# Masks on other engines, and new orders, in a two-layer attention and expert kernel on eight cores

## The chip, the cores and the metric

The program runs on one Trainium2 chip with 8 cores. The batch of 16 sequences is divided, two sequences to a core; every core holds all weights and none talks to another. The metric is the device time in microseconds of the slowest core. Three runs of the kernel before gave 221.09, 221.26 and 221.67 us, a median of 221.26 us.

## The reference, cut to what matters

Two layers, each on `x` of 16 x 256 x 256 in float32. Both have a causal attention with 16 heads of 16 channels beside a feed-forward part. Layer 0's feed-forward weights are 4-bit indices into a table `lut` of 16 values; layer 1's are eight experts of 176 channels, of which the two with the largest gate are weighted in, and one shared expert of 352.

```
def _L0_attn_ref(x, W_qkv, W_proj):
    attn = einsum('bhqd,bhkd->bhqk', q, k) * SCALE
    attn = where(tril, attn, -inf);  probs = softmax(attn)
    return einsum('bhqk,bhkd->bhqd', probs, v) @ W_proj.T
def _L0_ffn_ref(x, lut, gate_idx, up_idx, down_idx):
    h = silu(x @ lut[gate_idx].T) * (x @ lut[up_idx].T)
    return h @ lut[down_idx].T
def _L1_ffn_ref(x, gate_w, w1, w2, w3, sw1, sw2, sw3):
    comb = weights of the two best experts of 8, 0 for the others
    h = silu(einsum('nc,eic->eni', xf, w1)) * einsum('nc,eic->eni', xf, w2)
    y = einsum('enc,ne->nc', einsum('eni,eci->enc', h, w3), comb)
    return y + (silu(xf @ sw1.T) * (xf @ sw2.T)) @ sw3.T
xn = layernorm(x);  x = x + attn0(xn) + ffn0(xn)
xn = layernorm(x);  x = x + attn1(xn) + ffn1(xn)
```

## The kernel before, in words

A core's two sequences give four passes: rounds 0 and 1 are layer 0 of the two sequences, rounds 2 and 3 are layer 1 of the same. Each engine runs a list of steps written out by hand as a table, `ORDERS`; a step is a token such as `ST:0:3` (kind, round, number), each engine loops over its own list, and semaphores tie the lists together. An engine never takes a step before the one ahead of it in its list.

**Products in float32.** A float32 operand is split into a high and a low part, and `three()` (L565 to L567) makes three matmuls of one product. So each weight, and each activation that is multiplied, is copied by ScalarE (the high part; `HI`, `WHI`, `H`) and subtracted from the original by VectorE or GpSimd (the low part; `LO`, `WLO`, `H`).

**Layer 0's weights.** The indices arrive in four chunks (`IDX`). VectorE masks out the four bits of each index (`BIT`, L871), ScalarE makes eight candidate arrays `values` from bit 0 with the table (`VALUE`, L776; it needs `lutd`, the table's differences, which VectorE makes in `DIFF` once `lut` has landed, L864), and VectorE picks among them with seven predicated copies a chunk, 28 in all (`SELECT`, L879). Then ScalarE makes the high part (`WHI`), GpSimd the low one (`WLO`, L1046), and TensorE can take gate and up products (`G`) and down products (`D`) of the tiles that lie in the chunk. Tiles 4 and 5 of layer 0 need the last chunk.

**Attention.** `QK` and `V` are the projections, `STK` (24 DMAs a round, each issued by SyncE) stacks high and low parts of q and k in `stk`. `MAX` forms the scores of two heads in PSUM and `MXM` adds the causal mask to them by two bfloat16 matmuls of 128x256 against an identity (L636); VectorE reduces the maximum of each row (L983, L984). `NM` turns the maxima and DMAs put them into `stk` as a further row. `ST` forms the transposed scores less the maximum (L655), and ScalarE exponentiates them into `prob` (L828). In layer 0 a step `STM` adds the causal mask to the transposed scores ahead of the exponential, again by two bfloat16 matmuls of 128x256 (L664). In layer 1 there is no `STM`: after the exponential GpSimd sets the diagonal block's upper part of `prob` to zero with a select (`ST` in GpSimd's list, L1079). `PV` multiplies with the values (L681, L684), `TR`, `OT` and `PROJ` finish. `MAX`, `ST` and most others write into one of two PSUM pairs, `paira` and `pairb`, in turn, so a step waits until the one two before it is read out.

**Expert weights of layer 1.** `LT` finds the two best gates and forms `comb` (on VectorE, twice, at columns 0 and 32). `CT` transposes it on TensorE; ScalarE copies the rows out (L811, L812), VectorE makes the low part of a copy, and `CB` (L616) multiplies by a 0/1 matrix `esel` loaded by GpSimd to spread the weights of the three tiles in which the experts' last 48 channels lie together; ScalarE copies that to `combB` (L817). The other eight tiles' weights go to DRAM (`KEEP`) and come back repeated over all partitions by one DMA of 1 MB a round (`SPREAD`, L554). GpSimd multiplies each hidden tile by its weights (`G` in GpSimd's list, L1089).

**Filling.** `WARM` is eight matmuls of zeros into a part of `pv` that nobody reads.

The lines that the steps of the prediction touch are L525 and L479 to L494 (loads), L864 to L887, L983 and L984 (VectorE), L627, L636, L655, L664, L681 and L616 (TensorE), L1046, L1059 and L1079 (GpSimd).

```
                    pool.affine_select(out=diag, in_=diag, compare_op=ALU.is_ge, fill=0.0, base=0,
                                       pattern=[[0, 4], [1, P]], channel_multiplier=-1).then_inc(masked, 1)
```

## Time and profile before

| | |
|---|---|
| median of 3 runs | 221.26 us |
| the profiled execution, its own time | 221.16 us |
| its span, slowest core (core 0) | 219.2 us |
| spans of the 8 cores | 216.0 to 219.2 us |
| TensorE busy, share of the span | 191.8 us, 87% |
| VectorE | 159.5 us, 73% |
| ScalarE | 131.1 us, 60% |
| GpSimd | 95.2 us, 43% |

A span runs from a core's first instruction to its last; 1.96 us of the profiled execution's own time lie around it. Names in the profile: PE is TensorE (PEld its weight load), DVE VectorE, ACT ScalarE, POOL GpSimd, SP SyncE. A matmul's end is modelled and the next begins before it, so the start of one and the start of the next tell what it takes of the engine. PEclk is the granted share of TensorE's clock of 2.4 GHz.

### The profile page before, as it was taken

Reading aid. Unit: us, or ns where it says so; the run is one execution under the profiler, and the core shown is the slowest. Engines: PE = TensorE matmul, PEld = TensorE weight load, DVE = VectorE, ACT = ScalarE, POOL = GpSimd, SP = SyncE. Lnnn points to the kernel's source line nnn. Section 1 sums busy time; section 2 is a strip of 40 time slices with the busy share of each in tenths; the row PEclk is TensorE's granted clock in tenths of the full one; section 3 lists DMA queues with packets and bytes.
Section 4 is the critical chain, followed back from the end, with each engine's and each line's share of the span. In section 5 each row is a group of like instructions: output and inputs, shape, how many; then the busy total and the mean of one; then the engine's idle time right before and its main releaser. Section 6 shows DMA issues by size and latency. Waiting matters only on the chain.

```text
span 219.2 us, 4589 instructions; the slowest of 8 cores (216.0 to 219.2 us)
## 1 busy us (share of the span) xinstructions
PE 191.8 (87%) x1706; PEld 164.8 (75%) x1706; DVE 159.5 (73%) x314; ACT 131.1 (60%) x224; POOL 95.2 (43%) x97
## 2 busy tenths in 40 slices
PE   0376399998999999989998999899999999999993
PEld 0366387685588977779997778778869988889993
DVE  2389998999999998367599654986387674544663
ACT  0699981988998857856637512537623635654040
POOL 5104014310441337363964995674981144343220
PEclk9999757999999999999999999999999999999999
DMA  4860456602653001999503576002653005000001
GB/s 107 245 217 0 67 95 104 171 4 38 106 88 62 4 0 13 252 263 320 168 21 54 91 240 142 7 3 43 103 95 56 3 2 194 2 0 3 28 20 48
DMA packets 10276, 19.05 MB, mean 87 GB/s; under 512 B 2560, under 2 KB 3984, under 8 KB 10000
## 3 DMA queue, kind: packets, MB, share of 16 engines
q1 hardware_dynamic: 10176, 18.68, 35.9%
q8 instruction: 13, 0.21, 0.4%
q0 software_dynamic: 80, 0.10, 0.2%
q14 instruction: 7, 0.06, 0.1%
HBM read 11.87 MB, written 0.54 MB: 57 GB/s over the span
## 4 chain that ended last, share of the span: by engine, by line
PE 51%; DVE 18%; issue 4%; ACT 2%; SPq 2%; DMA 1%; POOL 1%; DVEq 0%
PE gu L565 5%; PE gu L566 5%; PE gu L567 5%; PE acc L565 4%; DVE values L879 4%; PE pv L681 4%; PE acc L567 3%; PE acc L566 3%; DVE mx L984 3%; PE pairb L655 3%; PE paira L655 2%; PE paira L627 2%; SPq L502 2%; DVE mx L983 2%; PE pv L684 1%
## 5 line engine op out<-in xcount | busy, mean ns | idle before, releaser
L879 DVE COPY_PREDICATED values<-bits,values 128x1024 f32<-128x1024 uint16 (+1 forms) x28 | 38.0, 1387 | 1.5 <-ACT values L776 1.0
L565 PE MATMUL gu<-xT,wG 128*128 128x256 f32 x112 | 32.6, 291 | 0.1
L566 PE MATMUL gu<-xT,wG 128*128 128x256 f32 x112 | 31.6, 282 | 0.0
L567 PE MATMUL gu<-xT,wG 128*128 128x256 f32 x112 | 31.5, 281 | 0.0
L1059 POOL TENSOR_TENSOR hs<-hb,hs 128x256 fp32r<-128x256 f32 (+1 forms) x18 | 16.2, 903 | 30.4 <-ACT hs L855 30.3
L855 ACT CAST hs<-hb 128x256 fp32r<-128x256 f32 (+1 forms) x40 | 16.1, 406 | 19.5 <-POOL hb L1089 9.5
L1089 POOL TENSOR_TENSOR hb<-hb,combB 128x256 f32<-128x256 f32 x22 | 16.5, 754 | 23.2 <-DVE hb L1022 22.3
L1027 DVE TENSOR_TENSOR hs<-hb,hs 128x256 fp32r<-128x256 f32 x22 | 11.5, 528 | 18.2 <-ACT hs L855 18.2
L1015 DVE SCALAR_TENSOR_TENSOR th<-th,gu 128x256 f32<-128x256 f32 (+1 forms) x40 | 16.5, 413 | 10.4 <-ACT th L846 10.2
L776 ACT ACTIVATE values<-bits,lut,lutd 128x1024 f32<-128x1024 uint16 x16 | 18.7, 1231 | 7.1 <-DVE bits L871 5.4
L565 PEld LDWEIGHTS gu<-xT,wG 128*128 128x128 f32 x112 | 21.1, 188 | 1.2 <-DVE hb L1022 0.6
L846 ACT ACTIVATE th<-gu 128x256 f32<-128x256 f32 (+1 forms) x40 | 15.2, 382 | 11.4 <-PE gu L567 11.3
L566 PEld LDWEIGHTS gu<-xT,wG 128*128 128x128 f32 x112 | 21.1, 188 | 0.0
L567 PEld LDWEIGHTS gu<-xT,wG 128*128 128x128 f32 x112 | 21.1, 188 | 0.0
L776 ACT ACTIVATE values<-bit0b,lut,lutd 128x1024 f32<-128x1024 uint16 (+1 forms) x16 | 20.6, 1332 | 0.0
L1053 POOL TENSOR_TENSOR wG<-rawG,wG 128x1024 fp32r<-128x1024 f32 x7 | 16.7, 2385 | 4.0 <-ACT wG L766 4.0
L1046 POOL TENSOR_TENSOR wA<-values,wA 128x1024 fp32r<-128x1024 f32 (+1 forms) x3 | 7.4, 2451 | 25.2 <-ACT wA L781 25.0
L828 ACT ACTIVATE prob<-pairb 128x768 f32<-128x768 f32 x17 | 13.8, 811 | 7.0 <-PE pairb L655 3.6
L1022 DVE SCALAR_TENSOR_TENSOR hb<-th,gu 128x256 f32<-128x256 f32 (+1 forms) x40 | 16.8, 421 | 1.4
L565 PE MATMUL acc<-wA,hs 128*128 128x256 f32 x56 | 16.8, 301 | 1.0 <-POOL hs L1059 0.4
L711 PE MATMUL paira<-ident,xn 128*128 128x128 f32 x12 | 2.8, 380 | 14.9 <-DVE xn L937 14.9
L567 PE MATMUL acc<-wA,hs 128*128 128x256 f32 x56 | 15.7, 280 | 0.0
(192 smaller groups left out, 579.3 us busy)
## 6 DMA issues: line engine op xcount, KB each, us to landing
stk<-split SPq DMA_DIRECT2D x96, 64.0 KB, 2.4
rawG<-w_lin SPq DMA_DIRECT2D x7, 512.0 KB, 11.4
rawA<-w_lin SPq DMA_DIRECT2D x8, 256.0 KB, 5.1
combB<-comb_kept SPq DMA_DIRECT2D x2, 1024.0 KB, 6.6
rawQ<-w_lin SPq DMA_DIRECT2D x1, 776.0 KB, 4.5
idx<-idx SPq DMA_DIRECT2D x3, 256.0 KB, 7.0
rawB<-w_lin SPq DMA_DIRECT2D x1, 768.0 KB, 8.7
xt<-x_in SPq DMA_DIRECT2D x2, 256.0 KB, 5.0
```

The costliest lines, as they stand in the source:

```text
L565: pe.matmul(out, lhs(0), rhs(0), start=start, stop=False, **more)
L566: pe.matmul(out, lhs(0), rhs(1), start=False, stop=False, **more)
L567: return pe.matmul(out, lhs(1), rhs(0), start=False, stop=stop, **more)
L776: act.activation(value_of(r, j), bit_of(r, 0), ACT.Identity, scale=lutd[:, j:j + 1], bias=lut[:, 2 * j:2 * j + 1]).then_inc(value_done, 1)
L846: act.activation(th[rows, g % 2, :], gu[g % 2][rows, 0, :], ACT.Tanh, scale=0.5).then_inc(tanh_done, 1)
L855: act.copy(hs[rows, g % 3, 0, :], hb[rows, g % 2, :]).then_inc(h_hi, 1)
L879: dve.copy_predicated(value_of(r, kept), bit_of(r, bit), value_of(r, other)).then_inc(select_done, 1)
L1015: dve.scalar_tensor_tensor(th[rows, g % 2, :], th[rows, g % 2, :], 1.0, gu[g % 2][rows, 0, :], ALU.add, ALU.mult)\
L1022: dve.scalar_tensor_tensor(hb[rows, g % 2, :], th[rows, g % 2, :], 0.5, up_of(g, r, j), ALU.mult, ALU.mult).then_inc(hid_done, 1)
L1053: pool.tensor_tensor(piece(r, 1), raw_piece(r), piece(r, 0).bitcast(F32), ALU.subtract)\
L1059: pool.tensor_tensor(hs[rows, g % 3, 1, :], hb[rows, g % 2, :], hs[rows, g % 3, 0, :].bitcast(F32), ALU.subtract).then_inc(h_lo["pool"], 1)
L1089: pool.tensor_tensor(hb[:, g % 2, :], hb[:, g % 2, :], combB[:, j - TS, :], ALU.mult).then_inc(weighted, 1)
```

## The change

1. Layer 0's `STM` is gone. GpSimd's select `ST` now runs in all four rounds (16 more of them), and `PV` of layer 0 waits on it.
2. `MXM` is made of four matmuls on quarters of the array, 64 partitions by 64 columns: two of 64x(2x128) for the upper 64 rows and two of 64x(2x64) for the lower ones, in place of two of 128x(2x128).
3. `CB`, `esel` with its DMA on GpSimd's queue, the second `comb` and its low part are gone. The experts' last 48 channels are laid out in the weights so that in all three tiles 16 partitions belong to each expert; one DMA spreads the weights for these, and two DMAs of half the size each spread those of the eight other tiles.
4. `qkv0` is loaded and split as `qk0` and `v0`; ScalarE starts with an exponential of two numbers, before which its table is loaded; `WARM` waits for the `PV` steps ahead of it to be read.
5. All five tables are new. At the start SyncE issues the first indices, the table, both sequences and then the weights.

```
@@ ORDERS, SyncE
-        LOAD:qkv0 LOAD:wo0 STK:0:0 STK:0:1 STK:0:2 STK:0:3 LOAD:qkv1 NM:0:0 NM:0:1 STK:1:0 STK:1:1 STK:1:2 STK:1:3
+        IDX:0 LUT XL:0 XL:1 LOAD:qk0 MASKS IDENT IDX:1 LOAD:v0 IDX:2 IDX:3 LOAD:qkv1 STK:0:0 STK:0:1 STK:0:2 STK:0:3
...
@@ SyncE
+                    if j == 0:
+                        sp.wait_ge(comb_in_dram, 16 * (r - B + 1))
+                        sp.wait_ge(qk_lo, 1)
+                    done = TS + NE // 2 * (j + 1) if j < 2 else NF[1]
                     if r > B:
-                        sp.wait_ge(weighted, TE * (r - B))
-                    sp.dma_start(combB[:, 0:NE, :], comb_kept[r - B].partition_broadcast(P)).then_inc(comb_spread, 16)
+                        sp.wait_ge(weighted, TE * (r - B - 1) + done - TS)
+                    if j < 2:
+                        part = slice(NE // 2 * j, NE // 2 * (j + 1))
+                        sp.dma_start(combB[:, part, :], comb_kept[r - B, part].partition_broadcast(P))\
+                            .then_inc(comb_spread[j], 16)
+                    else:
+                        sp.dma_start(combB[:, NE, :], comb_kept[r - B].unsqueeze(1).broadcast_to([NE, EPART, S]))\
+                            .then_inc(comb_spread[j], 16)
@@ TensorE
                     pe.wait_ge(comb_cleared, 1)
+                    wait(pe, pv_out, PV_BEFORE[s])
...
-                elif kind == "CB":
...
-                    for r2 in range(2):
-                        diag = banks(("MAX", r, j))[:, r2, :].rearrange("p (a c) -> p a c", c=P)[:, 0:4:3, :]
-                        mm = pe.matmul(diag, identb[:, :], maskb[:, 0:1, :].broadcast_to([P, 2, P]), start=False,
-                                       stop=True, skip_group_check=True)
+                    for half in range(2):
+                        for r2 in range(2):
+                            rows = slice(HALF_P * r2, HALF_P * (r2 + 1))
+                            diag = banks(("MAX", r, j))[HALF_P * half:HALF_P * (half + 1), r2, :]\
+                                .rearrange("p (a c) -> p a c", c=P)[:, 0:4:3, HALF_P * half:]
+                            mm = pe.matmul(diag, eyeb[rows, :], maskb[rows, 0:HALF_P * (2 - half)].unsqueeze(1)
+                                           .broadcast_to([HALF_P, 2, HALF_P * (2 - half)]), start=False, stop=True,
+                                           skip_group_check=True)
...
-                elif kind == "STM":
...
                 elif kind == "PV":
...
-                    if r < B:
-                        unit_read(pe, ("ST", r, 2 * j))
-                        unit_read(pe, ("ST", r, 2 * j + 1))
-                    else:
-                        pe.wait_ge(masked, NPAIR * (r - B) + 2 * j + 2)
+                    pe.wait_ge(masked, NPAIR * r + 2 * j + 2)
@@ ScalarE
+            act.wait_ge(neg_half_set, 1)
+            act.activation(rsum[:, :], negh[:, :], ACT.Exp)
...
                 elif kind == "CT":
                     unit_filled(act, s)
                     wait(act, comb_in_dram, 16 * (r - B))
-                    act.copy(comb_rows, banks(s)[0:NE, 0, 0:S]).then_inc(comb_rows_done, 1)
-                    act.copy(combT[0:40, :], banks(s)[0:40, 0, 0:S]).then_inc(comb_hi, 1)
-                elif kind == "CB":
...
+                    act.copy(comb_rows[:, :], banks(s)[0:NE, 0, 0:S]).then_inc(read_out(s), 1)
@@ GpSimd
-                    if j == TS:
-                        pool.wait_ge(comb_spread, 16 * (r - B + 1))
-                    elif j == TS + NE:
-                        unit_read(pool, ("CB", r, None))
-                    pool.tensor_tensor(hb[:, g % 2, :], hb[:, g % 2, :], combB[:, j - TS, :], ALU.mult).then_inc(weighted, 1)
+                    if (j - TS) % (NE // 2) == 0:
+                        pool.wait_ge(comb_spread[(j - TS) // (NE // 2)], 16 * (r - B + 1))
+                    pool.tensor_tensor(hb[:, g % 2, :], hb[:, g % 2, :], combB[:, min(j - TS, NE), :], ALU.mult).then_inc(weighted, 1)
```

**GpSimd in layer 0**, from the low part of the first chunk of layer 0's weights (`wA<-values`) to that of the last chunk. Before:

```order
L1046 TENSOR_TENSOR wA<-values,wA 128x1024
L1046 TENSOR_TENSOR wC<-values,wC 128x1024
L1046 TENSOR_TENSOR wA<-values,wA 128x1024
L1059 TENSOR_TENSOR hs<-hb,hs 128x256 x6
L1046 TENSOR_TENSOR wA<-values,wA 128x736
L1046 TENSOR_TENSOR wC<-values,wC 128x512
```

And now:

```order
L1016 TENSOR_TENSOR wC<-values,wC 128x1024
L1029 TENSOR_TENSOR hs<-hb,hs 128x256
L1049 AFFINE_SELECT prob<-prob 128x512 x6
L1016 TENSOR_TENSOR wA<-values,wA 128x1024
L1029 TENSOR_TENSOR hs<-hb,hs 128x256 x2
L1049 AFFINE_SELECT prob<-prob 128x512 x3
L1029 TENSOR_TENSOR hs<-hb,hs 128x256
L1049 AFFINE_SELECT prob<-prob 128x512
L1029 TENSOR_TENSOR hs<-hb,hs 128x256
L1016 TENSOR_TENSOR wA<-values,wA 128x736
```

Ten selects now stand ahead of the last chunk's low part, and six more behind it.

**TensorE, the transposed scores of round 0** (`stk` into a pair is `ST`, `maskb,identb` is `STM`, `prob,vaug` is `PV`). Before:

```order
L655 MATMUL pairb<-stk 128x256 x4
L664 MATMUL pairb<-maskb,identb 128x256 x2
L655 MATMUL paira<-stk 128x256 x4
L664 MATMUL paira<-maskb,identb 128x256 x2
L681 MATMUL pv<-prob,vaug 32x256 x4
L684 MATMUL pv<-prob,vaug 32x128 x4
```

And now:

```order
L649 MATMUL pairb<-stk 128x256 x4
L649 MATMUL paira<-stk 128x256 x4
L649 MATMUL pairb<-stk 128x256 x4
L649 MATMUL paira<-stk 128x256 x4
L663 MATMUL pv<-prob,vaug 32x256 x4
L666 MATMUL pv<-prob,vaug 32x128 x4
```

The masks between the scores are gone and four score steps stand in a row.

**VectorE at the last predicated copies of layer 0** (128x1248), with round 1's maxima (`mx`) and two gate steps (`th`, `hb`). Before:

```order
L983 TENSOR_REDUCE mx<-pairb 128x2
L984 TENSOR_REDUCE mx<-pairb 128x2
L879 COPY_PREDICATED values<-bits,values 128x1248
L1015 SCALAR_TENSOR_TENSOR th<-th,gu 128x256
L1022 SCALAR_TENSOR_TENSOR hb<-th,gu 128x256
L879 COPY_PREDICATED values<-bits,values 128x1248 x2
L988 RECIPROCAL rden<-pairb 128x32
```

And now:

```order
L956 TENSOR_REDUCE mx<-paira 128x2
L957 TENSOR_REDUCE mx<-paira 128x2
L857 COPY_PREDICATED values<-bits,values 128x1248 x2
L956 TENSOR_REDUCE mx<-paira 128x2
L957 TENSOR_REDUCE mx<-paira 128x2
L988 SCALAR_TENSOR_TENSOR th<-th,gu 128x256
L995 SCALAR_TENSOR_TENSOR hb<-th,gu 128x256
L982 TENSOR_TENSOR xt<-xt,acc 128x512
L961 RECIPROCAL rden<-pairb 128x32
```

The last maximum of round 1 and one gate step have moved from ahead of the last predicated copy to behind it.

## Rows read from the trace of the kernel before

**Rows 1.** The page, its busy tenths in 40 slices of the span

```profile
PE   0376399998999999989998999899999999999993
DVE  2389998999999998367599654986387674544663
...
POOL 5104014310441337363964995674981144343220
```

**Rows 2.** Busy time by stretch: us from:to, length, busy us (instructions) of each engine, granted clock

```profile
core 0: us, PE busy (x) PEld busy (x) DVE busy (x) ACT busy (x) POOL busy (x), PEclk, DMA share, GB/s
...
22.40:50.10 27.70, 23.27 (x168) 18.75 (x168) 26.12 (x40) 21.23 (x23) 5.55 (x2) 0.82 0.45 87
50.10:81.50 31.40, 30.31 (x307) 24.30 (x311) 30.32 (x45) 26.38 (x40) 8.44 (x6) 1.00 0.32 52
81.50:101.80 20.30, 19.08 (x198) 15.95 (x191) 12.87 (x25) 13.76 (x28) 11.63 (x12) 1.00 0.68 191
101.80:165.00 63.20, 59.00 (x518) 50.87 (x519) 45.03 (x102) 31.47 (x67) 46.26 (x42) 1.00 0.43 97
165.00:219.20 54.20, 50.67 (x474) 46.13 (x466) 31.08 (x81) 23.20 (x58) 16.64 (x24) 1.00 0.12 35
```

**Rows 3.** Timeline of VectorE, 74 to 82 us: start, length, instructions

```profile
74.87 0.43 DVE L983 TENSOR_REDUCE mx<-pairb 128x2 f32<-128x256 f32 x1
75.20 0.70 DVE L984 TENSOR_REDUCE mx<-pairb 128x2 f32<-128x512 f32 x1
75.79 1.59 DVE L879 COPY_PREDICATED values<-bits,values 128x1248 f32<-128x1248 uint16 x1
77.26 0.42 DVE L1015 SCALAR_TENSOR_TENSOR th<-th,gu 128x256 f32<-128x256 f32 x1
77.72 0.42 DVE L1022 SCALAR_TENSOR_TENSOR hb<-th,gu 128x256 f32<-128x256 f32 x1
78.06 3.38 DVE L879 COPY_PREDICATED values<-bits,values 128x1248 f32<-128x1248 uint16 x2
```

**Rows 4.** Timeline of GpSimd, 80 to 87 us; in brackets idle time and what ended it

```profile
80.22 2.45 POOL L1059 TENSOR_TENSOR hs<-hb,hs 128x256 fp32r<-128x256 f32 x2 [7.09 <-ACT hs L855]
82.87 1.78 POOL L1046 TENSOR_TENSOR wA<-values,wA 128x736 fp32r<-128x736 f32 x1 [0.20 <-ACT wC L781]
84.60 1.29 POOL L1046 TENSOR_TENSOR wC<-values,wC 128x512 fp32r<-128x512 f32 x1
86.02 0.74 POOL L1059 TENSOR_TENSOR hs<-hb,hs 128x256 fp32r<-128x256 f32 x1
```

**Rows 5.** Timeline of TensorE, the masks of the exponentials alone and in a pair

```profile
54.43 0.50 PE L655 MATMUL pairb<-stk 49*128 49x256 f32 x4
54.86 0.39 PE L664 MATMUL pairb<-maskb,identb 128*128 128x256 bf16 x2
55.19 0.50 PE L655 MATMUL paira<-stk 49*128 49x256 f32 x4
...
77.58 0.40 PE L655 MATMUL paira<-stk 49*128 49x256 f32 x4
77.91 0.39 PE L664 MATMUL pairb<-maskb,identb 128*128 128x256 bf16 x2
78.14 0.38 PE L664 MATMUL paira<-maskb,identb 128*128 128x256 bf16 x2
```

**Rows 6.** Timeline of TensorE, a mask of the maxima ahead of a product of layer 1

```profile
133.88 0.50 PE L627 MATMUL pairb<-stk 48*128 48x256 f32 x4 [0.45 <-DMA stk<-split]
134.31 0.39 PE L636 MATMUL pairb<-maskb,identb 128*128 128x256 bf16 x2
134.46 0.36 PE L565 MATMUL acc<-wA,hs 128*128 128x256 f32 x1
```

**Rows 7.** Timeline of TensorE, the spread of the expert weights in round 2

```profile
146.50 0.62 PE L616 MATMUL pairb<-combT,wB 40*128 40x256 f32 x3
147.04 0.49 PE L644 MATMUL paira<-ident,mx 128*8 128x128 f32 x3
```

**Rows 8.** The instructions of L1079, GpSimd's select in layer 1: least/median/most ns

```profile
L1079 POOL TENSOR_SCALAR_AFFINE_SELECT prob<-prob x16: 624/635/853, 140.7 to 196.6; 128x512 f32<-128x512 f32 x16
```

**Rows 9.** Timeline of VectorE, the start

```profile
3.75 0.75 DVE L927 BATCH_NORM_STATS2 stats<-xt 128x6 f32<-128x256 f32 x2 [3.75 <-DMA xt<-x_in]
...
8.03 0.17 DVE L864 TENSOR_TENSOR lutd<-lut 128x8 f32<-128x8 f32 x1 [2.81 <-DMA lut<-lut_in]
```

More of the change, by code:

```diff
@@ L30 @@
 P = 128
+HALF_P = P // 2
 S = 256
@@ L80 @@
 N_GPIECE, N_DPIECE = NF[1] // 2, NF[1] // 2
-PIECES = [("qkv0", "act", "dve"), ("wo0", "act", "dve"), ("qkv1", "act", "dve"),
+PIECES = [("qk0", "act", "dve"), ("v0", "act", "dve"), ("wo0", "act", "dve"), ("qkv1", "act", "dve"),
           ("wo1", "act", "pool")] \
@@ L197, in filled_by @@
         return ("MXM", r, j)
-    if kind == "ST" and r < B:
-        return ("STM", r, j)
     return s
@@ L205 @@
 ADDS = {r: [s for s in ORDER["dve"] if s[0] in ("YA", "YP", "YF") and s[1] == r] for r in range(R)}
+PV_BEFORE = {s: sum(t[0] == "PV" for t in ORDER["pe"][:i]) for i, s in enumerate(ORDER["pe"]) if s[0] == "WARM"}
 SUM_NTH = {step(t): n for n, t in enumerate(SUMS)}
@@ L340, in build @@
         comb = sb("comb", [P, BLK, 40])
[L341 to L343 removed]
+        comb_rows = sb("comb_rows", [NE, S])
         pair = [ctx.enter_context(nc.psum_tensor(f"pair{n}", [P, 2, 512], F32)) for n in "ab"]
@@ L368, in build @@
         masks_loaded, const_loaded, ones_set = sem("masks_loaded"), sem("const_loaded"), sem("ones_set")
-        esel_loaded, comb_cleared = sem("esel_loaded"), sem("comb_cleared")
-        comb_rows_done, comb_in_dram, comb_spread = sem("comb_rows_done"), sem("comb_in_dram"), sem("comb_spread")
+        comb_cleared = sem("comb_cleared")
+        comb_in_dram, comb_spread = sem("comb_in_dram"), [sem(f"comb_spread{n}") for n in range(3)]
         idx_loaded = [sem(f"idx_loaded{n}") for n in range(N_CHUNKS)]
@@ L579, in _ @@
                     unit_read(pe, ("X", r, None))
-                    piece_ready(pe, ("qkv0", "qkv1")[r // B])
+                    piece_ready(pe, ("qk0", "qkv1")[r // B])
                     for qk in range(2):
@@ L591, in _ @@
                     unit_read(pe, ("X", r, None))
-                    piece_ready(pe, ("qkv0", "qkv1")[r // B])
+                    piece_ready(pe, ("v0", "qkv1")[r // B])
                     wide = D + NE if kind == "VR" else D
@@ L656, in _ @@
                                            stk[rows, 1, j, kb * P:(kb + 1) * P], stk[rows, 0, j, :],
[L657 to L665 removed]
+                                           start=kb == 1, stop=True, skip_group_check=True)
                     mm.then_inc(unit_ready, 1)
@@ L800, in _ @@
                     else:
-                        wait(act, comb_done, 4 * (r - B))
+                        wait(act, comb_done, 2 * (r - B))
                         act.copy(lg[:, :, :], banks(s)[:, :, D:D + NE]).then_inc(read_out(s), 1)
@@ L1108, in gate_up, with twice @@
         return np.ascontiguousarray(w.transpose(4, 1, 3, 0, 2)).reshape(P, -1)
+    def twice(m):
+        return np.concatenate([m, m])
     def by_tile(w):
-        return np.concatenate([w[:, 0:P].reshape(NE * P, D), w[:, P:].reshape(NE * EREST, D)])
+        rest = w[:, P:].reshape(NE, TE - NE, EPART, D).transpose(1, 0, 2, 3)
+        return np.concatenate([w[:, 0:P].reshape(NE * P, D), rest.reshape(NE * EREST, D)])
     wqkv = a["L0_attn_W_qkv"]
     qkv0 = np.concatenate([wqkv[0:D][order], wqkv[D:2 * D][order], wqkv[2 * D:]]).T
-    w0_lin = np.concatenate([rows(qkv0), rows(a["L0_attn_W_proj"].T)], axis=1)
+    w0_lin = np.concatenate([rows(qkv0[:, 0:2 * D]), rows(qkv0[:, 2 * D:]), rows(a["L0_attn_W_proj"].T)], axis=1)
     gi, ui, di = a["L0_ffn_gate_idx"], a["L0_ffn_up_idx"], a["L0_ffn_down_idx"]
@@ L1149, in layout @@
         "rope_in": rope.astype(f), "ident_in": np.eye(P, dtype=f),
-        "masks_in": (np.concatenate([np.eye(P, dtype=f), mask, mask.T], axis=1).view(np.uint32) >> 16).astype(np.uint16),
-        "esel_in": esel,
+        "masks_in": (np.concatenate([twice(np.eye(HALF_P, dtype=f)), twice(mask[0:HALF_P])], axis=1)
+                     .view(np.uint32) >> 16).astype(np.uint16),
         "iota_in": np.tile(np.arange(NE, dtype=f), (P, 1)),
```

219 lines of the change are left out of this document (91 added, 128 removed).

## The prediction

> **What bounds the kernel now.** I read the page's busy tenths first [rows 1], to see who is full where. VectorE stands at 8 or 9 from slice 2 to slice 14, some 8 to 82 us, and falls to 3 and 6 right behind it; TensorE stands at 9 from slice 8 to the end; GpSimd never does for long. The table of stretches says the same in microseconds [rows 2]. From 22.4 to 81.5 us VectorE is busy 56.44 of 59.1 us (26.12 and 30.32). From 101.8 us on TensorE is busy 109.67 of 117.4 us and VectorE 76.1. So there are two bounds. In layer 0 it is VectorE's list up to the last predicated copy: that copy ends at 81.44 us [rows 3], the low part of the last chunk follows on GpSimd and ends at 85.89 us [rows 4], and only then can tiles 4 and 5 be multiplied. In layer 1 it is TensorE. An edit is worth what it takes from the list that is full where the edit stands. A saving on TensorE ahead of 81.5 us is worth little: its 53.58 busy us from 22.4 on hold modelled ends and fillers.
>
> **The sum is made against the profiled execution's own 221.16 us**, 0.10 us below the median of 221.26, so it stands for both. About 0.3% (0.7 us) is what a measurement here can tell from no change.
>
> **1. Masks of the exponentials, TensorE.** Sixteen pairs of matmuls go. A mask between scores takes 0.33 us from its start to that of the next scores (54.86 to 55.19), in a pair of masks 0.23 us (77.91 to 78.14) [rows 5]; 16 of them are 3.7 to 5.3 us. Ten stand before 81.5 us, beside VectorE's full list, and are worth nothing: what covers them is the dequantisation, and without it they would be worth some 2.3 us. Six stand in the stretch from 81.5 to 101.8 us, where TensorE is busy 19.08 of 20.30 us [rows 2]: at most 6 x 0.23 = 1.4 us. There `PV` now waits for a select, and GpSimd's list puts a weight's low part between the selects of round 1, so I take 0.3 us.
>
> **2. Masks of the exponentials, GpSimd.** Sixteen selects come, each 0.635 us on GpSimd in layer 1 [rows 8]. GpSimd is busy 8.44 of 31.4 us in the stretch to 81.5 [rows 2], so its own time is free. What isn't free is VectorE's. Two low parts on GpSimd that began at 80.22 us, in the middle of a predicated copy that ended at 81.44, took 2.45 us, where one alone takes 0.74 us [rows 3, 4]: 2.45 less 1.48 is 0.97 us of waiting, most of the rest of the copy. GpSimd waits for VectorE's predicated copy. Whether the copy waits for GpSimd no row shows. Ten selects stand ahead of the last copy: by the one end the copies lose nothing, by the other 10 x 0.635 = 6.4 us. The first six fall among the five copies of the third chunk that stand nearly in a row; I give five of those half the price (1.6 us) and the other five 0.08 us each, as between them VectorE reduces maxima out of PSUM and the select has room: **+2.0 us**, nearer to the free end. Behind a select waits `PV`, and behind `PV` ScalarE's list with its candidate arrays and TensorE's next maxima. GpSimd, busy 8.44 of 31.4 us, keeps up with one select an exponential; I put nothing on it.
> The Trainium skill, SBUF — State Buffer, section "Who interferes with whom", speaks against the change: a VectorE instruction with two SBUF inputs and a GpSimd instruction that reads SBUF exclude each other, and whichever issues first holds the port to its end. The trace agrees for one direction, with the 0.97 us above. By that rule in both directions it would be the 6.4 us, and the time 4.4 us above my sum; it is the first rival.
>
> **3. Steps moved behind the last predicated copy.** VectorE's last maximum of round 1 (74.87 to 75.79, 0.92 us) and one gate step (77.26 to 78.06, 0.80 us) [rows 3] now stand behind it. The list ahead of it is shorter by **1.7 us**. They return later, where VectorE is busy 12.87 of 20.3 us [rows 2], so nothing is paid back. For the two to be needed late, the scores of round 1 come late too; TensorE has other products there.
>
> **4. The start and the first maxima.** Before, VectorE waited 2.81 us for the table, though the first sequence was there at 3.75 us [rows 9]. Now the table goes out second and the sequence third, so the sequence may land behind the table. If nothing else were gained or lost, the start would be up to 2.8 us better, or up to 8.03 less 3.75 = 4.3 us worse for the first normalisation. `qk0` alone is smaller than `qkv0`, but its low part now waits behind five more steps in VectorE's list. I take 0 for the start. `V:0` moves ahead of the stacked rows' arrival and makes room for the first maxima; between 22.4 and 50.1 us VectorE is idle 27.70 less 26.12 = 1.58 us, with TensorE's clock at 0.82 [rows 2]. Half of that: **-0.8 us**. With `WARM` gone ahead of the first projection the clock there may stay low longer, inside this term's doubt. SyncE's queue gets two small loads among the stacked rows; they take an issue each and their data is needed late.
>
> **5. Masks of the maxima.** Four matmuls on quarters. Four matmuls of the scores on halves of the array, 256 columns each, take 0.33 us (77.58 to 77.91), where 4 x 256 columns at 2.4 GHz would be 0.43; two masks on the whole array take 0.23 us [rows 5]. So halves overlap. Alone between other shapes the scores take 0.43 us (54.43 to 54.86): 0.10 us is the price of changing the shape [rows 5]. If quarters overlap too, a mask takes some 0.11 us less; but a mask ahead of a product on the whole array cost 0.15 us and no change of shape [rows 6], and now it costs one. I counted the changes of shape in TensorE's list: 49 before and 61 now in layer 1. So in layer 1: 16 x -0.11 + 12 x 0.10 = **-0.6 us**, with bounds of -1.8 (changes free) and +2.9 (no overlap: 768 columns, 0.32 us, so +0.11 instead of -0.11, and the changes). In layer 0 it stands beside VectorE: nothing.
>
> **6. Expert weights.** `CB` took 0.54 us (146.50 to 147.04) [rows 7], twice, in TensorE's full stretch: **-1.1 us**. The copies on ScalarE and the small steps on VectorE and GpSimd's load stand beside it: nothing. The three smaller DMAs land the first half earlier than 1 MB did; that helps GpSimd, which isn't full: nothing. Four more `WARM` at the layers' border stand where TensorE waits for the rotated q and k; nothing, if they do not outlast the wait.
>
> **7. The new orders as such** can't be priced from rows. TensorE's 4.2 idle us from 101.8 to 165 [rows 2] are what an order could win there, and a bad order could lose as much. I take 0 and put 2 us either way into the range.
>
> Sum: -1.7 - 0.8 + 2.0 (to 81.5 us) - 0.3 (to 101.8 us) - 0.6 - 1.1 (layer 1) = -2.5; 221.2 - 2.5 = 218.7. I call it **218.8**.
>
> **The rivals.**
> - *The port excludes both ways.* Every select ahead of the last copy costs VectorE its 0.635 us. For it: GpSimd's waiting in [rows 4]. Against it: much of VectorE's time in the stretch goes to steps out of PSUM. 6.4 in place of 2.0: **223.2**, slower. It decides from 0.45 us a select, where the 2.5 gained outside are eaten (2.5 + 2.0 = 4.5 over ten).
> - *Selects are free and TensorE gets all its room.* No copy waits (-2.0) and the six late masks count in full (-1.0): **215.8**.
> - *The start is late.* The table's small load holds the first sequence, the stacked rows and all maxima come 2 us later: **220.8**, about no change.
> - *Quarters don't overlap.* The mask then reads 0.32 us in place of 0.21: 16 x 0.22 = 3.5 more in layer 1: **222.3**. The Trainium skill, TensorEngine Tiling (Array Packing), section "Key Properties", says that tiles run in parallel and that a change of the tiling drains the array. The trace shows the first for halves and the second as 0.10 us [rows 5]; quarters no row shows.
>
> **How the numbers follow.** Forecast 0.42 (its own range 217.3 to 220.5), port 0.15, free selects 0.19, late start 0.14, no overlap 0.10. Faster: 0.38 of the forecast, 0.19, and 0.06 of the others: 0.63. Within 0.3%: 0.04 of the forecast and 0.08 of late start and overlap: 0.12. Slower: 0.15 + 0.10: 0.25. The range reaches from below the free selects, 215.0, to the port, 223.3; some 0.18 is left outside.
>
> **What the profile after would show.** The last predicated copy (L857) should end near 81 us, 0.5 earlier; at 77 selects were free, at 85 the port rival is right, and single copies will be longer than 1.6 us. The first normalisation after 7 us, and first maxima later than 33 us, speak for the late start. A quarter mask should take 0.1 us of TensorE and the product behind it 0.1 more; 0.3 says no overlap. From the first transpose of layer 1 to the end was 117.4 us; it should be 115.8. If TensorE is idle over 5 us there, the order is at fault, and my sum is wrong at step 7.

## The result, and the profile after

The changed kernel takes **224.53 us** (median of 4 runs, 224.12 to 225.17), against 221.22 for the kernel before on the same chip: 1.0149 of it, with an interval of 1.012 to 1.0177. It is slower by 3.3 us, above my forecast of 218.8 and outside its range. The profiled execution took 224.12 us, its slowest core (core 2) 222.4. Some executions of these kernels fall into a slower state, in which one die's cores run at a lower granted clock, and the medians, ratios and core counts here leave those out.

The page after, its busy tenths, with TensorE's granted clock in the last row:

```profile
PE   0055598678589999989899899999989999999993
...
DVE  1799999869997999537859758689956395463673
...
POOL 5310040067831476984486787579673332664140
PEclk9999589889956999999999999999999999999999
```

Beside [rows 1], VectorE's full stretch lasts a slice longer and TensorE has weaker slices from 6 to 11 (the first slice is 0). New to me is the last row. The kernel before shows there:

```profile
PEclk9999757999999999999999999999999999999999
```

Before, TensorE fell to 1.2 GHz only early, on this core from 25 to 35 us. After, core 2 falls again at 43 to 47 us and at 60 to 70 us. I cut all eight cores of both profiled executions at four instructions of VectorE: the low part of round 0's q and k (`QK:0`), that of round 1's (`QK:1`), the end of the last predicated copy, and the first step behind it that multiplies layer 1's q and k with the rotary table ("layer 1's split"). The medians of the eight cores, in us:

| | start to QK:0 | to QK:1 | to the last copy | to layer 1's split | to the end |
|---|---|---|---|---|---|
| before | 21.2 | 26.7 | 32.6 | 28.4 | 109.3 |
| after | 21.3 | 26.8 | 36.6 | 30.6 | 106.1 |
| difference | +0.1 | +0.1 | **+4.0** | **+2.2** | **-3.2** |

So layer 1 won more than I forecast, and layer 0 lost twice that. The third stretch on core 2 of after, cut where the clock fell and rose (columns as in [rows 2]):

```profile
48.58:60.50 11.92, 8.06 (x88) 5.56 (x86) 11.55 (x12) 10.85 (x16) 8.88 (x8) 0.99 0.43 70
60.50:70.00 9.50, 8.53 (x56) 5.51 (x56) 8.37 (x13) 4.82 (x7) 2.85 (x2) 0.50 0.32 69
70.00:85.58 15.58, 15.43 (x147) 13.34 (x146) 14.65 (x19) 9.98 (x16) 8.14 (x7) 0.99 0.17 27
```

and on core 0 of before:

```profile
48.88:60.50 11.62, 10.72 (x119) 6.46 (x118) 10.85 (x14) 10.63 (x16) 2.38 (x1) 1.00 0.43 70
60.50:70.00 9.50, 9.15 (x92) 8.01 (x94) 9.39 (x17) 8.77 (x14) 2.98 (x3) 1.00 0.51 84
```

TensorE issued 88 matmuls in the first piece in place of 119 and was busy 8.06 of 11.92 us; then it was granted 0.50, got 56 through in 9.5 us in place of 92, and ScalarE (4.82 us busy in place of 8.77) and VectorE went short. VectorE has a loss of its own, seen in its timeline and GpSimd's on core 2 of after:

```profile
50.94 0.74 DVE L849 TENSOR_SCALAR bits<-idx 128x1024 uint16<-128x1024 uint16 x2
51.60 1.76 DVE L857 COPY_PREDICATED values<-bits,values 128x1024 f32<-128x1024 uint16 x1
53.26 0.89 DVE L849 TENSOR_SCALAR bit0b<-idx 128x1248 uint16<-128x1248 uint16 x1
54.08 5.03 DVE L857 COPY_PREDICATED values<-bits,values 128x1024 f32<-128x1024 uint16 x3
...
60.75 2.60 DVE L849 TENSOR_SCALAR bits<-idx 128x1248 uint16<-128x1248 uint16 x2
...
82.02 3.56 DVE L857 COPY_PREDICATED values<-bits,values 128x1248 f32<-128x1248 uint16 x2
```

```profile
51.39 4.90 POOL L1049 TENSOR_SCALAR_AFFINE_SELECT prob<-prob 128x512 f32<-128x512 f32 x4 [1.74 <-ACT prob L806]
56.53 3.03 POOL L1049 TENSOR_SCALAR_AFFINE_SELECT prob<-prob 128x512 f32<-128x512 f32 x2 [0.24 <-ACT prob L806]
60.27 2.35 POOL L1016 TENSOR_TENSOR wA<-values,wA 128x1024 fp32r<-128x1024 f32 x1 [0.71 <-ACT wA L766]
```

Six selects take 7.9 us in place of 6 x 0.635 [rows 8]: they wait for copies. A copy under them takes 1.76 us where the same form took 1.32 at 49.72: it waits for a select. And two steps of bits take 2.60 us, one of them 2.21, under the low part on GpSimd at 60.27: it is held until that low part ends, and I call this the hold. It stands on seven of the eight cores of after and on none of before. The last copy ends at 85.58 us, 81.44 before [rows 3].

### The profile page after: what moved, and what is told of

Read it like the earlier page. It is cut to its first block, busy times and chain, and to the rows that moved or that the text cites. A ratio compares the mean times of both kernels' runs of the same rounds, so it can differ in the third digit from the quotient of the medians.

```text
span 222.4 us, 4671 instructions; the slowest of 8 cores (219.3 to 222.4 us)
## 1 busy us (share of the span) xinstructions
PE 188.5 (85%) x1732; PEld 161.4 (73%) x1732; DVE 165.4 (74%) x309; ACT 129.3 (58%) x222; POOL 110.7 (50%) x112
## 4 chain that ended last, share of the span: by engine, by line
PE 48%; DVE 14%; DMA 4%; issue 4%; ACT 3%; SPq 3%; DVEq 0%; ACTq 0%
PE gu L564 7%; DVE values L857 6%; PE gu L565 6%; PE gu L566 5%; PE acc L564 4%; PE acc L565 3%; PE acc L566 3%; DMA rawG<-w_lin 2%; PE pv L663 2%; PE pairb L649 2%; DMA stk<-split 2%; DVE bits L849 1%; SPq L481 1%; PE paira L617 1%; PE paira L564 1%
## 5 line engine op out<-in xcount | busy, mean ns | idle before, releaser
L857 DVE COPY_PREDICATED values<-bits,values 128x1024 f32<-128x1024 uint16 (+1 forms) x28 | 40.0, 1451 | 0.8
L1049 POOL TENSOR_SCALAR_AFFINE_SELECT prob<-prob 128x512 f32<-128x512 f32 x32 | 27.6, 872 | 17.1 <-ACT prob L806 17.0
L1029 POOL TENSOR_TENSOR hs<-hb,hs 128x256 fp32r<-128x256 f32 (+1 forms) x18 | 15.6, 868 | 19.5 <-ACT hs L833 19.4
L1057 POOL TENSOR_TENSOR hb<-hb,combB 128x256 f32<-128x256 f32 x22 | 17.1, 781 | 15.8 <-DVE hb L995 13.4
L1000 DVE TENSOR_TENSOR hs<-hb,hs 128x256 fp32r<-128x256 f32 x22 | 13.9, 633 | 13.1 <-ACT hs L833 13.0
L806 ACT ACTIVATE prob<-pairb 128x768 f32<-128x768 f32 x18 | 14.6, 811 | 9.4 <-PE pairb L649 9.2
L1016 POOL TENSOR_TENSOR wA<-values,wA 128x1024 fp32r<-128x1024 f32 (+1 forms) x3 | 6.6, 2202 | 20.3 <-ACT wA L766 19.4
```

What stands on the lines that cost most here:

```text
L857: dve.copy_predicated(value_of(r, kept), bit_of(r, bit), value_of(r, other)).then_inc(select_done, 1)
L1029: pool.tensor_tensor(hs[rows, g % 3, 1, :], hb[rows, g % 2, :], hs[rows, g % 3, 0, :].bitcast(F32), ALU.subtract).then_inc(h_lo["pool"], 1)
L1057: pool.tensor_tensor(hb[:, g % 2, :], hb[:, g % 2, :], combB[:, min(j - TS, NE), :], ALU.mult).then_inc(weighted, 1)
```

## The experiments

Fifteen kernels, timed in rounds beside the kernel before. For each I give the same stretches, as medians of the eight cores of the profiled execution. A core "kept its clock" in a stretch if the granted clock did not fall to 0.50 there, and "fell" if it did. e2, e3, e4 and e8 leave out all or most of layer 0's causal mask on the exponentials, so they compute something else.

### e1: layer 0's masks back on TensorE

```
@@ ORDERS, TensorE (behind each score), GpSimd (selects of rounds 0 and 1 out)
-  ST:0:0 ST:0:1 D:0:0 ST:0:2
+  ST:0:0 STM:0:0 ST:0:1 STM:0:1 D:0:0 ST:0:2 STM:0:2
@@ TensorE, PV
-  pe.wait_ge(masked, NPAIR * r + 2 * j + 2)
+  if r < B: (both exponentials read) else: pe.wait_ge(masked, ...)
@@ ORDERS, SyncE: ROPE, with which the mask's own load goes, moved up behind IDX:3
```

> The changed kernel with layer 0's masks of the exponentials back on TensorE (a mask of two whole-array matmuls right behind each transposed score), no select in layer 0, and PV waiting for the exponentials alone; all else as changed. In the changed kernel the last predicated copy ended at 85.58 us (81.44 before) and the first transpose of layer 1 began at 108.29 (101.76 before). Theory A, the shared port: sixteen selects stretch VectorE's copies and steps of bits; without them the last copy ends near 83.5 us and the kernel takes about 222, as 1.9 us of longer copies go. Theory B, waiting: PV waits for selects, TensorE idles and falls to half its clock near 61 us; without them the clock holds and the maxima come sooner; about 222 too. Theory C, the order: the lists as such are late, the last copy stays near 85 and the time near 224.

221.57 us, 1.0016 (0.9989 to 1.0044). To the last copy 32.35 us on every core, within 0.1, no core with half clock there; to layer 1's split 32.33. With TensorE's masks in place of the selects the loss against before is gone. But layer 1's gain hides another one: the new lists with masks on TensorE take 64.7 us over the two stretches where before took 61.0. Core 0 to the last copy:

```profile
45.87:78.22 32.35, 31.01 (x307) 22.87 (x305) 30.15 (x41) 25.70 (x37) 6.44 (x7) 1.00 0.34 59
```

VectorE's list here is that of the changed kernel, step for step. Its busy time, the median of eight cores, is 30.2 us, and in the changed kernel 34.4; its idle time is 2.1 and 2.2 us. So the 4.2 us by which this stretch differs (36.6 and 32.35) are VectorE's own steps grown longer: the twelve copies by 1.8 us (19.6 and 17.8), the bits by the rest, of which the hold is some 1.7.

### e2, e3, e4: the port without the wait, the wait without the port, neither

```
@@ e2, GpSimd, layer 0: select on xn; PV waits for the exponentials
+  diag = prob[...] if r >= B else xn[...]
@@ e3, GpSimd, layer 0: 128x8 in place of 128x512; PV waits for it
+  wide = P if r >= B else 8
@@ e4: selects of layer 0 out; PV waits for the exponentials
```

> The changed kernel, but in layer 0 the sixteen selects run on another array (xn, idle then), at the same places of GpSimd's list and of the same size, and PV waits for the exponentials alone, not for a select. So the port is used as in the changed kernel and nobody waits for a select; layer 0's causal mask on the exponentials is left out. Theory A (port): the copies are as long as in the changed kernel (12 copies behind QK:1 19.5 us), last copy 85, time 223.5 to 224.5. Theory B (PV and TensorE waiting for selects): last copy near 83, time near 222. Theory C (order): 224.

> The changed kernel, but in layer 0 a select works on 128x8 elements of prob in place of 128x512, at the same place in all lists, and PV waits for it. So everybody waits as in the changed kernel and the port is hardly used; most of layer 0's causal mask on the exponentials is left out. Theory A (port): the twelve copies behind QK:1 take 17.6 to 18 us as before, last copy 83.5, time 222. Theory B (waiting): last copy 85 and time 224, if the wait is one for the place in GpSimd's list; by a share if it is for the select's own time. Theory C (order): 224.

> The changed kernel without any mask of layer 0's exponentials: no select, no mask on TensorE, PV waits for the exponentials alone. This is the floor for both ways of masking. Theories A and B: last copy 83 or sooner and time 221.5 or less. Theory C (order): the last copy stays near 85, the time near 224. If this stands more than 1 us below the kernel with the masks on TensorE, those masks are worth something on the path with the new order, though I put them at nothing ahead of the last copy.

e2: 224.97 us, 36.6 to the last copy; the changed kernel's numbers. So waiting for a select costs nothing. e3: 222.4 us, 1.0054 (1.0009 to 1.01); e4: 222.0 us, 1.0023 (0.9981 to 1.0066). Without selects some 2 us came back, but e4 without any mask is no faster than e1 with all. The reason stands between two cores of e4's one execution, core 1 (212.3 us) and core 3 (220.2 us):

```profile
45.79:58.00 12.21, 9.97 (x119) 6.74 (x116) 11.81 (x18) 11.67 (x17) 2.54 (x3) 1.00 0.44 77
58.00:70.00 12.00, 11.95 (x118) 9.86 (x119) 11.83 (x20) 11.56 (x16) 4.12 (x4) 1.00 0.43 80
```

```profile
48.31:58.00 9.69, 6.81 (x70) 4.88 (x68) 9.10 (x10) 9.43 (x14) 0.72 (x1) 1.00 0.35 56
58.00:70.00 12.00, 10.88 (x85) 7.34 (x84) 10.74 (x16) 7.53 (x12) 3.37 (x2) 0.57 0.41 79
```

Same program, no select. Core 1's TensorE was busy 9.97 of 12.21 us, kept its clock and took 30.6 us to the last copy; core 3's was busy 6.81 of 9.69 us, fell, and took 35.5. On the five cores that kept their clock it took 30.6 to 31.2 us, on the three that fell 35.2 to 35.6, some 4.4 us more. That is not the price of the fall alone. The same three cores, and no other, also have the hold: a step of bits is begun just behind the start of GpSimd's low part. Core 1, where both steps of bits were begun before it, and core 3:

```profile
56.09 0.87 DVE L850 TENSOR_SCALAR bits<-idx 128x1248 uint16<-128x1248 uint16 x2
56.55 2.63 POOL L1017 TENSOR_TENSOR wA<-values,wA 128x1024 fp32r<-128x1024 f32 x1 [9.66 <-ACT wA L767]
```

```profile
59.03 3.04 DVE L850 TENSOR_SCALAR bits<-idx 128x1248 uint16<-128x1248 uint16 x2
59.08 2.64 POOL L1017 TENSOR_TENSOR wA<-values,wA 128x1024 fp32r<-128x1024 f32 x1 [9.70 <-ACT wA L767]
```

The hold is 2.2 us of the 4.4, and **some 2.2 us are left for the fall**. e3's eight cores separate the two: two with neither took 30.6 and 31.1 us, four with both 34.5 to 35.9, and two that fell without the hold 31.7 (3.4 us at half clock) and 33.4 (10.2 us), so by them the fall alone costs 0.9 to 2.5 us. Which brings which is open: on core 0 of e4 the hold ended at 60.3 us and the clock fell at 60.9, on core 3 both began at 59.4. Of the 48 cores of e4's six executions, 24 had a mean clock of 0.972 or more, with a median span of 215.2 us, and 24 had less, with 219.3. Of the changed kernel's 32, none had it.

### e5, e6: fillers against the fall

```
@@ ORDERS, TensorE: eight more WARM
+  WARM x2 behind WARM:3, and one each behind MXM:0:7, ST:0:3, G:0:1, MXM:1:0, MXM:1:1, MXM:1:2
@@ e6: the same, on e1
```

> The changed kernel with eight more WARM steps on TensorE: three around the last two masks of the maxima of round 0 (ahead of QK:1), five among the scores and maxima from ST:0:3 to MXM:1:2. All real work and every wait stays. In the changed kernel every core showed a second stretch at half clock between 48 and 70 us, most also one at 42 to 46; before no core had one after 35 us. Theory B (the missing masks let TensorE idle and its clock fall): the later half-clock stretches go, the last predicated copy ends near 82.5, and the time falls by 2 to 4 us to 220.5 to 222.5. Theory A (the port alone): the copies stay as long, the last copy near 84 or 85, and the time near 224.

> The changed kernel with layer 0's masks back on TensorE and no selects (as e1), and the same eight more WARM steps as e5. In e1 three cores that had no half clock after 35 us took 216.6 to 217.4 us, five with 3.4 us of it (41 to 46 us) took 217.7 to 219.9. Theory B: all cores are without it and the kernel takes 218 to 219.5. If the fillers cost more than the clock gives, it stays at 221.8.

e5: 224.37 us, 1.013 (1.0079 to 1.018); 37 of 48 cores now held a mean clock of 0.972, none of 32 without fillers, and the time is the changed kernel's all the same. All eight profiled cores still have the hold. The four that kept their clock took 35.0 to 35.5 us to the last copy, the four that fell 36.5 to 38.0, where the changed kernel took 36.6: with the clock back, the port's part stays. And fillers take time of their own: in e6, where every profiled core kept its clock, they cost 34.96 less 32.35 = 2.6 us to the last copy. Ahead of QK:1 they did help: all profiled cores of e6 took 25.4 to 25.9 us there, e1's fallen ones 26.9 to 27.9. e6 has two times, 223.59 and 224.64 us, too few for a verdict.

### e7, e8: in the kernel before, selects added, and masks taken out

```
@@ e7, GpSimd's list: the 16 selects of layer 0 put in; PV waits for them; STM stays
@@ e8, TensorE's list: the 16 STM out; nothing in their place
```

> The kernel before with sixteen selects on GpSimd added in layer 0, and PV waiting for them; the masks on TensorE stay (so the selects set zeros to zero). It prices selects alone, with TensorE's filling as before. Theory A (port): the copies are stretched by some 2 us, the last copy ends near 83.5 to 84 in place of 81.4, time 223 to 224. Theory B (it takes the missing TensorE work as well): the clock holds, the last copy ends within 1 us of before and the time is 221 to 222.

> The kernel before with layer 0's masks of the exponentials (STM) left out and nothing in their place; so the causal mask of layer 0's exponentials is left out. It prices the sixteen pairs of matmuls alone. My prediction put those ahead of the last copy at nothing and the six behind it at 0.3 to 1.4 us: 219.8 to 220.9. Theory B: TensorE idles more between the scores, some cores fall to half clock after 35 us, their last copy is later than 81.4, and the time is no better than before or worse, 221 to 224, while cores that hold the clock take 213 to 217.

e7 is the price of the selects with the clock at its upper level: seven profiled cores took 34.6 us to the last copy in place of 32.6, **+2.0**, and 29.7 to layer 1's split in place of 28.4, **+1.3**. VectorE's steps on core 1 of before and of e7, from the split to the last copy:

```profile
L879 DVE COPY_PREDICATED values<-bits,values 128x1248 f32<-128x1248 uint16 (+1 forms) x12 | 17.5, 1480 | 0.4
L871 DVE TENSOR_SCALAR bits<-idx 128x1248 uint16<-128x1248 uint16 x3 | 1.4, 478 | 0.1
```

```profile
L875 DVE COPY_PREDICATED values<-bits,values 128x1248 f32<-128x1248 uint16 (+1 forms) x12 | 18.6, 1564 | 0.4
L867 DVE TENSOR_SCALAR bits<-idx 128x1248 uint16<-128x1248 uint16 x3 | 2.0, 694 | 0.1
```

The copies grow by 1.1 us and the bits by 0.6. Timed, e7 took 226.87 us, 1.0231 (1.0172 to 1.0289), more than the profiled 224.46: of its 40 cores 11 showed a mean clock under 0.972, one of them in the profiled execution (median span 223.6 against 220.3). e8, with less work for TensorE and nothing for GpSimd, took 221.97 us, 1.0015 (0.9986 to 1.0044): taking the masks out gained nothing, as all eight profiled cores fell for 3.4 to 10.2 us, and seven of them took 33.5 to 34.9 us to the last copy. Behind the last copy it took 28.0 to 28.4 in place of 28.4.

### e9, e10, e11: quarters alone, all edits in before's lists, then layer 1's lists

```
@@ e9: the kernel before with MXM as in the change (four matmuls, 64 partitions by 64 columns)
@@ e10: the changed kernel with e1's masks and all five lists of before, in the new names
@@ e11: as e10, from X:2 on the changed kernel's lists
-  ... OT:1 G:1:5 X:2 PROJ:1 QK:2 G:2:0 D:1:4 WARM:8 D:1:5 G:2:1 G:2:2 VR:2
+  ... OT:1 G:1:5 X:2 PROJ:1 QK:2 WARM D:1:4 G:2:0 D:1:5 G:2:1 WARM WARM WARM VR:2
```

> The kernel before with only the masks of the maxima changed: four matmuls on 64x64 quarters, as in the change, in all four rounds. Masks of the exponentials, lists and expert weights as before. My sum gave quarters -0.6 us in layer 1 (bounds -1.8 and +2.9) and nothing in layer 0. If that holds: 220.5 us; VectorE's first split of layer 1 to the end takes 108.5 where before it took 108.3 to 109.7 on the eight cores. The rival in which quarters don't overlap would give +2.9. By theory B (less TensorE work lets the clock fall) a core may show half clock after 35 us now, and then take 2 to 4 us longer.

> All of the change but its lists and its selects: quarters, expert weights by three DMAs without CB, the two weight pieces, the early exponential, masks of the exponentials on TensorE as before, and the lists of the kernel before in the new names. If the lists are what gave layer 1 its gain (106.1 us from VectorE's first split of layer 1 to the end in the changed kernel, 109.1 before), this takes 219.5 to 220.5 with some 107.4 us there (-0.6 for quarters, -1.1 for CB); if quarters and CB gave it all, 106.1 there and 218.2.

> As e10, but with the changed kernel's lists from the first transpose of layer 1 on (and its loads of layer 1's weights). Layer 0 is before's, with masks on TensorE and no select. If layer 0's part is as before (21.2 us to the first split of q and k, 26.7 to round 1's, 32.5 to the last predicated copy, 28.4 to layer 1's first split) and layer 1 takes 106.1, the spans are 214 to 216 and the time some 217.5 us, faster than both kernels. If layer 1's lists rest on what the new layer 0 leaves (other loads first), it stays at 219 or more.

e9: 221.45 us, 1.0022 (0.9988 to 1.0055). On the six cores that kept their clock, layer 1 took 108.2 to 108.7 us, on before's eight 108.3 to 109.7 (medians 108.5 and 109.25): -0.8, with the two ranges overlapping. On two it took 111.6 and 112.4, as the clock fell there at 133 to 140 us; here those of e9's core 1 and core 0:

```profile
133.00:140.00 7.00, 6.44 (x33) 6.03 (x34) 5.94 (x12) 1.02 (x2) 4.09 (x4) 0.53 0.27 59
```

```profile
133.00:140.00 7.00, 6.70 (x63) 5.50 (x64) 6.87 (x12) 2.77 (x5) 5.13 (x6) 1.00 0.08 29
```

e10: 223.08 us, 1.0094 (1.0056 to 1.0132). Four cores kept their clock and took 108.3 to 108.5, -0.1 against e9; four fell and took 111.3 to 113.4. So these edits without new lists are slower than the kernel before. **e11: 218.0 us, 0.9867 (0.9838 to 0.9897)**, faster than both kernels. Layer 1 takes 105.3 us, 3.1 less than e10's cores at full clock, and none fell in it before its last 2 us.

### e12, e13: two readings of the border

```
@@ e12, on the changed kernel
   ScalarE, GpSimd: HI:gu1_0, LO:gu1_0 behind ST:1:7;  SyncE: LOAD:dn1_3 behind LOAD:gu1_0
@@ e13, on e1
-  VectorE: ... MAX:1:6 SELECT:3:5 SELECT:3:6 MAX:1:7 G:1:1
+  VectorE: ... MAX:1:6 MAX:1:7 SELECT:3:5 G:1:1 SELECT:3:6
   TensorE: MAX:1:7 MXM:1:7 behind MXM:1:6
```

> The changed kernel with three steps moved at the layers' border: ScalarE's high part of gu1_0 and GpSimd's low part of it behind the last two exponentials and selects of layer 0, and SyncE's load of gu1_0 ahead of that of dn1_3. In the changed kernel ScalarE stood still for 1.52 us at this high part, whose load landed at 95.87, with OT:0, PV:1:1 and two exponentials behind it; from the last predicated copy to VectorE's first split of layer 1 it took 30.2 to 31.0 us on the eight cores, 28.4 before. If that wait is what the border lost, it falls to 28.8 to 29.3 and the kernel to 223; if the border is late since the last maximum of round 1 stands behind the last copy (MAX:1:7, my step 3), it stays at 30 or more.

> The kernel of e1 (all of the change, but layer 0's masks on TensorE) with my step 3 undone: on VectorE the last maximum of round 1 stands again ahead of the last two predicated copies and the gate step G:1:1 ahead of the last one, and on TensorE the scores of that maximum stand right behind those of the one before. e1 took 32.35 us from round 1's split of q and k to the last copy and 32.33 from there to layer 1's first split (before: 32.57 and 28.39), all at full clock. If the late maximum and its chain (NM:1:1, its DMAs, the last exponentials) cost the border its 3.9 us, the copy ends 1.7 later and the border takes 28.6 to 30: a sum of 62.7 to 64 in place of 64.7. If it is something else in the new lists, the sum stays at 64.7 or rises.

e12 fell flat: 228.94 us, and 34.9 in place of 30.6 from the last copy to layer 1's split. On all cores the clock now fell once more at 101 to 111 us, behind this piece of core 3:

```profile
95.00:105.00 10.00, 6.99 (x84) 5.42 (x83) 6.02 (x6) 6.02 (x12) 7.37 (x6) 0.92 0.53 154
105.00:120.00 15.00, 14.70 (x108) 14.10 (x108) 9.00 (x19) 4.12 (x9) 7.34 (x8) 0.83 0.36 90
```

In this piece TensorE waited 2.6 us in one go for the low part of a hidden tile, which in GpSimd's list now stood behind the moved low part of `gu1_0`. So moving the weight's two steps back made a longer wait than the 1.52 us that it was to save. e13: 223.83 us, 35.46 us to the last copy (+3.1) and 30.97 behind it (-1.4).

### e14, e15: the new start, and selects in the good version

```
@@ e14, on e11: the changed kernel's lists up to QK:1
@@ e15, on e11: STM out, selects in at the places of e7
```

> The kernel of e11 (before's layer 0, masks on TensorE, the changed kernel's layer 1) with the changed kernel's lists up to QK:1 as well. From round 0's split of q and k to round 1's it took 25.4 us in e1 on cores without half clock at 41 to 46 us, 26.9 to 27.9 with it, and 26.6 in e11. With the clock held: 1.2 us less than e11, spans 212 to 214, time 217. If it falls on most cores: as e11 or up to 1 us slower, 218 to 219.

> The kernel of e11 with layer 0's masks by GpSimd's select in place of TensorE's (all of the change but layer 0's lists). e11 took 218.0 us and no core had half clock between 48 us and layer 1. Port alone, from e7 (+2.0 us to the last copy, +1.3 to layer 1's first split): 221.3. Port and clock, as I read the changed kernel: half clock near 50 to 70 us on most cores, 34.6 to 37 us from round 1's split to the last copy, and 221 to 223. If selects are harmless in the old order: 218, and the lists of layer 0 alone made the change slow.

e14: 220.48 us, 0.9972 (0.995 to 0.9995), slower than e11. Six of eight cores fell at 40 to 47 us, and VectorE's three steps of bits that the new start puts off return behind QK:1 (33.3 in place of 32.6). e15: **223.2 us**, 1.0108 (1.0071 to 1.0144): 5.2 us above e11's 218.0 by this exchange alone, selects in and TensorE's masks out. All eight cores fell, from 50 to 53 us on for 6.8 to 13.7 us. Core 3 of e15 and of e11:

```profile
47.64:53.00 5.36, 2.82 (x26) 2.00 (x24) 5.26 (x4) 5.09 (x8) 2.55 (x2) 0.99 0.26 41
53.00:67.00 14.00, 12.97 (x109) 8.70 (x109) 10.71 (x15) 9.95 (x14) 10.12 (x10) 0.52 0.60 97
```

```profile
47.66:53.00 5.34, 4.45 (x48) 2.95 (x48) 5.21 (x5) 4.36 (x7) 0.00 (x0) 1.00 0.18 30
53.00:67.00 14.00, 13.36 (x155) 9.56 (x145) 12.89 (x25) 13.67 (x20) 5.37 (x4) 1.00 0.59 97
```

## Why the prediction was wrong, step by step

Put beside the measured stretches, the sum misses by 5.7 us (-2.5 forecast, +3.2 in the profiled executions, medians of eight cores):

| | steps | forecast | measured | from |
|---|---|---|---|---|
| up to QK:1 | 4 | -0.8 | +0.2 | after against before |
| the selects for TensorE's masks, layer 0 | 1, 2 | +1.7 | +2.5 | after (67.2) against e1 (64.7) |
| the rest of layer 0 behind QK:1 | 3, 7 | -1.7 | **+3.7** | e1 (64.7) against before (61.0) |
| layer 1 | 5, 6, 7 | -1.7 | -3.2 | after against before |

The largest miss, 5.4 us, is in layer 0's new lists (step 7, as step 3's own gain was there, e13), and it is tied to step 1. By step:

1. **Masks gone from TensorE: "worth nothing" ahead of the last copy.** This step failed. I asked what the masks cost and not what they kept up. With them no profiled core of before, e1, e10 or e11 fell between QK:1 and the last copy; without them all did in the changed kernel, e8 and e15, and three of eight in e4. The clearest pair is e7 and e15, with the same selects at the same places of layer 0: with the masks one core of eight fell, without them all eight (e15 has quarters too, with which e11 fell on none). A fall costs some 2 us (e4, less the hold; 0.9 to 2.5 in e3). The other half missed as well: at full clock the masks are not hidden in the new lists. They cost 1.2 to 1.7 us ahead of the last copy (30.6 to 31.2 in e4, 32.35 in e1) and 1.1 to 2.2 behind it (30.1 to 31.2, and 32.33), where the sum had 0 and 0.3. In before's lists the 0.3 behind the last copy was about right (e8: 28.0 to 28.4 for 28.4).
2. **Selects: +2.0 us on VectorE.** Measured 2.0 in before's lists (e7), but I left out 1.3 us behind the last copy. In the new lists VectorE's steps grew by 4.2 us (34.4 busy in the changed kernel, 30.2 in e1), of which the hold, a low part against a step of bits, is 1.7; I had priced selects against copies alone. The port works in both directions, as the first rival had it, but at 0.2 to 0.25 us a select (2.0 over ten, and 4.2 less 1.7) and not 0.635. By the Trainium skill, SBUF — State Buffer, section "Who interferes with whom", whichever instruction issues first holds the port; the traces agree, with a copy of 1.76 us for 1.32 and six selects of 7.9 us for 3.8. That `PV`'s waiting costs nothing held (e2).
3. **The last maximum and gate step, -1.7, nothing paid back.** The net was 1.7 (e13), the working wrong: 3.1 ahead and 1.4 paid back.
4. **Start 0, first maxima -0.8.** The start was +0.1: the first normalisation came late (7.30 us) and bound nothing. The maxima were 1.3 us faster where the clock held (25.4 in e1, e4 and e5, 26.7 before), but most cores fell at 41 to 47 us and gave it back; in the profiled execution of after the term is +0.1.

```profile
5.88 0.17 DVE L842 TENSOR_TENSOR lutd<-lut 128x8 f32<-128x8 f32 x1 [1.46 <-DMA lut<-lut_in]
...
7.30 0.75 DVE L905 BATCH_NORM_STATS2 stats<-xt 128x6 f32<-128x256 f32 x2 [0.92 <-DMA xt<-x_in]
```

5. **Quarters -0.6.** -0.8 where the clock held (e9). A quarter mask between a score and a product, on core 2 of after, takes 0.23 us to the start of the product (145.25 to 145.48), 0.15 before [rows 6]:

```profile
144.93 0.40 PE L617 MATMUL paira<-stk 48*128 48x256 f32 x4
145.25 0.30 PE L629 MATMUL paira<-maskb,eyeb 64*64 64x256 bf16 x4
145.48 0.39 PE L564 MATMUL acc<-wA,hs 128*128 128x256 f32 x1
```

   That is under the 0.32 us of no overlap even with a change of shape in it, so quarters overlap, and that rival is out. But the clock fell in layer 1 on two of e9's eight cores and on four of e10's, at 3 to 5 us each, and on none of before: the freed time is a likely reason, not a shown one, as e11 has the quarters too and fell on none.
6. **`CB` -1.1.** Mis-sized: -0.1 for this and e10's other edits together (e10 against e9, cores at full clock). I took TensorE's busy 0.54 us as path; why it wasn't I did not find.
7. **Orders 0, 2 either way.** This step failed, and it is the largest term: -3.1 in layer 1 (e11 against e10), and in layer 0 +3.7 with the masks on TensorE (e1 against before, 64.7 and 61.0), where step 3 alone had -1.7. Most of the 3.7 are the masks themselves in the new lists: e4's five cores at full clock, with the same lists and no mask, take 61.6 us over the two stretches, and in e1 TensorE is busy 31.0 of 32.35 us, so it is close to being the bound. The new lists of layer 0 want TensorE free of the masks, and freed of them TensorE loses its clock, or VectorE meets the low part. The other moves in these lists ate the 1.7 us that step 3 did give (e13). Which of them, and whether masks in pairs, as before had some, would cost less there than e1's single ones, stays open.

What happened to the forecast, then: layer 1 gave 3.2 us where I had 1.7; layer 0 took 6.2 in its two late stretches, where I had 0.0. No rival was this, but the first came nearest: it named the port at 223.2 us, and its signs were there, a last copy near 85 us (85.58) and single copies over 1.6 (1.76). VectorE's steps did take 4.2 us more than in e1. That its time lies 1.3 us from the measured one is still luck: it kept the sum's gain of 1.7 us for layer 0's lists, and e1 shows 3.7 us lost there with no select at all.

## What to carry to other kernels

Work on TensorE that looks hidden may hold its clock, so before a saving is put at nothing, read the granted clock of the stretch and what TensorE is busy for right ahead of it, on all cores. When cores of one execution differ, lay their lists side by side up to the first step that differs in length: in e4 the clock was only half of the difference, and a step of bits that came 0.2 to 0.5 us late the other. A program on eight cores is timed by the slowest, so a fall on three of eight costs as much as on all. Edits that pay only under a new order need that order: the same masks, quarters and weights gave 223.1 us in the old lists (e10), 218.0 with layer 1's new ones (e11) and 221.6 with layer 0's new ones too (e1).
